# Eight-core attention and RWKV kernel: zero products ahead of the data, another load order, the residual as a product, root gates on GpSimd, the last gate by tanh

### What is the reference?

```python
# layer 0: attention, x = layernorm(softmax(q k^T * scale + mask) v @ Wo + bo + x) * gamma + beta
# layer 1:
xn = _ln(x, ln1_w, ln1_b)
sx = _token_shift(xn, state[:, i1])
xxx = jnp.tanh((xn + sx * maa_x) @ maa_w1).reshape(b, l, 5, 1, EXTRA_MAA)
...
w = jnp.exp(-jnp.exp(time_decay + jnp.tanh(x5[:, :, 1] @ decay_w1) @ decay_w2))
g = jax.nn.silu(x5[:, :, 4] @ Wg.T)
...
_, outs = jax.lax.scan(step, s0, xs)                  # s = a + w * s over 64 tokens
...
var = jnp.mean((a4 - m) ** 2, axis=-1, keepdims=True)
att = ((a4 - m) * jax.lax.rsqrt(var + EPS)).reshape(b, l, E) * gn_w + gn_b
x = x + att * g @ Wo.T
xn2 = _ln(x, ln2_w, ln2_b)
sx2 = _token_shift(xn2, state[:, i0])
xk = xn2 + sx2 * ffn_maa_k
xr = xn2 + sx2 * ffn_maa_r
rr = jax.nn.sigmoid(xr @ ffn_Wr.T)
kk = jnp.square(jax.nn.relu(xk @ ffn_Wk.T))
x = x + rr * (kk @ ffn_Wv.T)
```

### What was edited?

- GpSimd signals after the first tile of zeros is written, and TensorE runs five products of that tile (256 columns each, results never read) before its first wait for data.
- The q weights move from ScalarE's queue to SyncE's, behind the context and x of group 0 and ahead of those of group 1. TensorE's list then has the q projection and first score product of group 0 ahead of the projections of group 1.
- The residual of the RWKV part is added in PSUM by a product with the identity, in `wob`; VectorE's `res2` goes, its statistics read PSUM, and ScalarE copies the sum to `x2` (`x2f`).
- The multiplication by the root of the group norm (`gate`) moves from VectorE to GpSimd.
- The last gate, before an exponential, an addition of one, a logarithm and an exponential, becomes one tanh on ScalarE, with a table load, and a fused add and multiply on VectorE; the third feed-forward weight is halved once by GpSimd.
- The lists of all engines are reordered.

```diff
@@ -270,6 +270,7 @@
 
             load_c(0)
             load_x(0)
+            load_w0(AT["wq"], AT["wo"], "wq_in")
             load_c(1)
             load_x(1)
             load_w0(AT["wo"], AT["wo"] + W0_COLS["wo"], "wo_in")
@@ -548,6 +549,7 @@
                 for c in range(2):
                     mm(T[i]["bank"][3 - m][:, E:2 * E], half(T[i]["ggb"], c)[:, m * P:(m + 1) * P],
                        W["woo"].rearrange("p (c n) -> p c n", c=2)[:, c, :], c == 0, False)
+                mm(T[i]["bank"][3 - m][:, E:2 * E], C["ident"], tile(T[i]["x0"][:, :], m), False, False)
 
             def wo1(i, m):
 
@@ -584,28 +586,33 @@
 
             def fvmm(i, m):
                 pe.wait_ge(S["kk"], 2 * i + m + 1)
+                pe.wait_ge(S["fvh"], 1)
                 for c in range(2):
                     last = mm(of_bank(T[i], 3, m), tile(T[i]["krelu"], m)[:, c * P:(c + 1) * P],
                               W["fv"].rearrange("p (c n) -> p c n", c=2)[:, c, :], c == 0, c == 1)
                 last.then_inc(S["fv_mm"], 1)
 
 
-            def cleared(i):
+            def warm(i, n):
+
+                pe.wait_ge(S["warm"], 1)
+                for _ in range(n):
+                    mm(T[i]["bank"][3][:, 0:TOK], T[i]["xgd"][:, 0:P], T[i]["xgd"])
                 pe.wait_ge(S["zeros"], 1)
 
-            cleared(0); v_proj(0); k_proj(0); q_proj(0); k_proj(1); qk(0, 0); q_proj(1); qk(0, 1); tr(0, 0, 0)
-            v_proj(1); tr(0, 0, 1); qk(0, 2); pv(0, 0); tr(0, 1, 0); qk(0, 3); tr(0, 1, 1); qk(1, 0)
-            tr(0, 2, 0); pv(0, 1); tr(0, 2, 1); qk(1, 1); pv(0, 2); tr(0, 3, 0); centerw(0); tr(0, 3, 1)
-            tr(1, 0, 0); qk(1, 2); pv(0, 3); tr(1, 0, 1); wo(0, 0); wo(0, 1); tr(1, 1, 0); tr(1, 1, 1); pv(1, 0)
-            qk(1, 3); tr(1, 2, 0); tr1(0, 0); tr1(0, 1); pv(1, 1); tr(1, 2, 1); w1mm(0); tr(1, 3, 0); pv(1, 2)
+            warm(0, 5); v_proj(0); k_proj(0); q_proj(0); qk(0, 0); v_proj(1); k_proj(1); qk(0, 1); tr(0, 0, 0)
+            q_proj(1); tr(0, 0, 1); qk(0, 2); pv(0, 0); tr(0, 1, 0); qk(0, 3); tr(0, 1, 1); qk(1, 0)
+            tr(0, 2, 0); pv(0, 1); tr(0, 2, 1); qk(1, 1); tr(0, 3, 0); pv(0, 2); tr(0, 3, 1); tr(1, 0, 0)
+            qk(1, 2); pv(0, 3); tr(1, 0, 1); centerw(0); wo(0, 0); wo(0, 1); tr(1, 1, 0); pv(1, 0); tr(1, 1, 1)
+            qk(1, 3); tr(1, 2, 0); pv(1, 1); tr1(0, 0); tr1(0, 1); tr(1, 2, 1); w1mm(0); tr(1, 3, 0); pv(1, 2)
             tr(1, 3, 1); w2mm(0, 0); w2mm(0, 1); w2mm(0, 2); w2mm(0, 3); pv(1, 3); w2mm(0, 4); wo(1, 0)
             wo(1, 1); dec1(0); v1mm(0); k1mm(0); r1mm(0); tr1(1, 0); dec2(0); tr1(1, 1); vrep(0, 0); w1mm(1)
             vrep(0, 1); w2mm(1, 0); w2mm(1, 1); w2mm(1, 2); gmm(0); vrep(0, 2); w2mm(1, 3); v1mm(1); dec1(1)
-            vrep(0, 3); k1mm(1); r1mm(1); dec2(1); vrep(1, 0); w2mm(1, 4); wob(0, 1); vrep(1, 1); rukmm(0)
-            wob(0, 0); vrep(1, 2); gmm(1); acc(0, 0); vrep(1, 3); rukmm(1); acc(0, 1); varg(0, 0); wob(1, 0)
-            acc(1, 0); varg(0, 1); wob(1, 1); wo1(0, 0); acc(1, 1); varg(1, 0); varg(1, 1); wo1(0, 1); tr2(0, 0)
-            wo1(1, 0); wo1(1, 1); tr2(0, 1); fkmm(0, 0); frmm(0, 0); fvmm(0, 0); tr2(1, 0); frmm(0, 1)
-            tr2(1, 1); fkmm(0, 1); fkmm(1, 0); frmm(1, 0); fkmm(1, 1); frmm(1, 1); fvmm(0, 1); fvmm(1, 0)
+            vrep(0, 3); k1mm(1); r1mm(1); dec2(1); vrep(1, 0); w2mm(1, 4); rukmm(0); vrep(1, 1); wob(0, 1)
+            wob(0, 0); vrep(1, 2); gmm(1); acc(0, 0); acc(0, 1); vrep(1, 3); varg(0, 0); varg(0, 1); rukmm(1)
+            wob(1, 1); wob(1, 0); wo1(0, 0); acc(1, 0); acc(1, 1); tr2(0, 0); varg(1, 0); varg(1, 1); wo1(0, 1)
+            fkmm(0, 0); wo1(1, 0); tr2(0, 1); wo1(1, 1); frmm(0, 0); fvmm(0, 0); tr2(1, 0); frmm(0, 1)
+            tr2(1, 1); fkmm(0, 1); fkmm(1, 0); frmm(1, 0); fvmm(0, 1); fkmm(1, 1); fvmm(1, 0); frmm(1, 1)
             fvmm(1, 1)
 
         @block.vector
@@ -678,7 +685,7 @@
                 spread(i, m, 1, "x0", tile(T[i]["x0"][:, :], m), "st1", "mv1")
 
             def spread2(i, m):
-                spread(i, m, 2, "x2", tile(T[i]["x2"], m), "st2", "mv2")
+                spread(i, m, 2, "wo1_mm", T[i]["bank"][3 - m][:, E:2 * E], "st2", "mv2")
 
             def ugf(i, m):
 
@@ -702,6 +709,7 @@
                 normal(i, 1, m, T[i]["x0"][:, :], "rstd1", T[i]["xh1"], "xh1")
 
             def normal2(i, m):
+                dve.wait_ge(S["x2"], 2 * i + m + 1)
                 normal(i, 2, m, T[i]["x2"], "rstd2", T[i]["xh2"], "xh2")
 
             def shift1(i):
@@ -780,17 +785,6 @@
                 v.tensor_tensor(two(tile(T[i]["xhg"], m)), of_tile(T[i]["bank"][1][:, :], m), of_tile(T[i]["gg"], m), ALU.mult)\
                     .then_inc(S["xhg"], 1)
 
-            def gate(i, m):
-                dve.wait_ge(S["rstdg"], 4 * i + 2 * m + 2)
-                dve.wait_ge(S["xhg"], 2 * i + m + 1)
-                y = tile(T[i]["xhg"], m)
-                v.tensor_tensor(y, y, tile(T[i]["rstd2"], m), ALU.mult).then_inc(S["yg"], 1)
-
-            def res2(i, m):
-                dve.wait_ge(S["wo1_mm"], 2 * i + m + 1)
-                v.tensor_tensor(tile(T[i]["x2"], m), T[i]["bank"][3 - m][:, E:2 * E], tile(T[i]["x0"][:, :], m), ALU.add)\
-                    .then_inc(S["x2"], 1)
-
             def shift2(i, m):
                 dve.wait_ge(S["xn2"], 4 * i + 2 * m + 2)
                 dve.wait_ge(S["row2"], i + 1)
@@ -813,10 +807,10 @@
                 ffn_mix(i, m, "fmr", T[i]["xr"], "xr")
 
             def rkf(i, m):
-                dve.wait_ge(S["rrc"], 4 * i + 2 * m + 2)
+                dve.wait_ge(S["re"], 2 * i + m + 1)
                 dve.wait_ge(S["fv_mm"], 2 * i + m + 1)
-                v.tensor_tensor(tile(T[i]["rr"], m), tile(T[i]["rr"], m), of_bank(T[i], 3, m), ALU.mult)\
-                    .then_inc(S["rk"], 1)
+                v.scalar_tensor_tensor(tile(T[i]["rr"], m), tile(T[i]["rr"], m), 1.0, of_bank(T[i], 3, m), ALU.add,
+                                       ALU.mult).then_inc(S["rk"], 1)
 
             def outf(i, m):
                 dve.wait_ge(S["rk"], 4)
@@ -827,33 +821,32 @@
...
+            v.memset(eps[:, 3:4], 0.5)
...
-            k_ev(0); kbdf(0, 0); v_ev(0); k_ev(1); masked(0, 0, 0); maxf(0, 0, 0); masked(0, 0, 1)
-            maxf(0, 0, 1); masked(0, 1, 0); masked(0, 1, 1); maxf(0, 1, 0); kbdf(1, 0); maxf(0, 1, 1)
...
-            spread0(1, 0); spread0(1, 1); decp(0); ugf(1, 0); x0f(1, 0); spread1(1, 0); ugf(1, 1); x0f(1, 1)
-            normal1(1, 0); spread1(1, 1); normal1(1, 1); outer(0, 0); scan(0, 0); shift1(1); outer(0, 1)
-            mixes(1, 0); mixes(1, 1); mixes(1, 2); ggate(0); outer(0, 2); scan(0, 1); scan(0, 2); outer(0, 3)
-            scan(0, 3); outer(1, 0); scan(1, 0); outer(1, 1); bonusf(0); scan(1, 1); outer(1, 2); ggate(1)
-            scan(1, 2); outer(1, 3); bonusf(1); xhgf(0, 0); scan(1, 3); gate(0, 0); receive(1, 3); res2(0, 0)
-            xhgf(0, 1); spread2(0, 0); gate(0, 1); xhgf(1, 0); xhgf(1, 1); normal2(0, 0); gate(1, 0); res2(0, 1)
-            spread2(0, 1); gate(1, 1); shift2(0, 0); normal2(0, 1); mixk(0, 0); res2(1, 0); mixr(0, 0)
-            res2(1, 1); spread2(1, 0); spread2(1, 1); shift2(0, 1); normal2(1, 0); mixr(0, 1); normal2(1, 1)
-            mixk(0, 1); shift2(1, 0); mixk(1, 0); mixr(1, 0); shift2(1, 1); mixk(1, 1); rgatep(0, 0)
-            rgatep(0, 1); mixr(1, 1); rkf(0, 0); rgatep(1, 0); rgatep(1, 1); rkf(0, 1); rkf(1, 0); rkf(1, 1)
-            outf(1, 1)
+            v_ev(0); k_ev(0); kbdf(0, 0); masked(0, 0, 0); maxf(0, 0, 0); masked(0, 0, 1); maxf(0, 0, 1)
+            k_ev(1); masked(0, 1, 0); masked(0, 1, 1); maxf(0, 1, 0); v_ev(1); maxf(0, 1, 1); kbdf(1, 0)
...
+            mixes(1, 0); mixes(1, 1); ggate(0); mixes(1, 2); outer(0, 2); scan(0, 1); outer(0, 3); scan(0, 2)
+            scan(0, 3); outer(1, 0); scan(1, 0); outer(1, 1); bonusf(0); scan(1, 1); outer(1, 2); scan(1, 2)
+            ggate(1); xhgf(0, 0); outer(1, 3); xhgf(0, 1); scan(1, 3); bonusf(1); receive(1, 3); spread2(0, 0)
+            normal2(0, 0); xhgf(1, 0); xhgf(1, 1); shift2(0, 0); mixk(0, 0); spread2(0, 1); normal2(0, 1)
+            mixr(0, 0); spread2(1, 0); spread2(1, 1); shift2(0, 1); normal2(1, 0); mixr(0, 1); normal2(1, 1)
+            mixk(0, 1); shift2(1, 0); mixk(1, 0); mixr(1, 0); shift2(1, 1); mixk(1, 1); mixr(1, 1); rkf(0, 0)
+            rkf(0, 1); rkf(1, 0); rkf(1, 1); outf(1, 1)
@@ -914,6 +907,11 @@
                     s.activation(seqs_of_tile(now(T[i]["xn1"][:, :]), c, m), seqs(of_bank(T[i], 1, m)[:, c * P:(c + 1) * P]),
                                  ACT.Identity, bias=V("ln1b", c), scale=V("ln1w", c)).then_inc(S["xn1"], 1)
 
+            def x2f(i, m):
+
+                act.wait_ge(S["st2"], 2 * i + m + 1)
+                s.copy(tile(T[i]["x2"], m), T[i]["bank"][3 - m][:, E:2 * E]).then_inc(S["x2"], 1)
+
             def xn2f(i, m):
                 act.wait_ge(S["tr2_mm"], 2 * i + m + 1)
                 for c in range(2):
@@ -1058,11 +1053,10 @@
 
             def rexp(i, m):
```

(102 more changed lines are left out.)

### Where does the old version spend its time?

One profiled execution on the slowest core, in us unless ns is written; L12 is line 12 of the kernel. 1 busy time (PEld: TensorE's weight loads), 2 busy tenths in 40 slices (PEclk: granted clock), 3 DMA queues, 4 the chain that ended last, 5 costly groups with the idle time before them and its releaser, 6 DMA issues.

```text
span 121.1 us, 2411 instructions; the slowest of 8 cores (117.2 to 121.1 us)
## 1 busy us (share of the span) xinstructions
PE 107.3 (89%) x876; PEld 72.0 (59%) x876; DVE 91.4 (75%) x186; ACT 71.1 (59%) x181; POOL 70.7 (58%) x80
## 2 busy tenths in 40 slices
PE   0079999999998899989999999999999898999990
PEld 0076555545956567667875676665553464678960
DVE  0004278899969992488865999999999998999752
ACT  0400306697858997994969518355015846687980
POOL 8002867789999907039963399992999910000051
PEclk9999999999999999999999999999999999999999
DMA  2899979720000000000000000000000000000013
GB/s 59 198 309 291 329 221 302 255 78 4 5 3 3 5 0 3 5 0 0 0 0 5 0 0 0 0 0 5 0 0 0 0 0 3 3 0 5 0 43 130
DMA packets 3468, 6.86 MB, mean 57 GB/s; under 512 B 896, under 2 KB 1920, under 8 KB 3200
## 3 DMA queue, kind: packets, MB, share of 16 engines
q1 hardware_dynamic: 2736, 5.91, 16.4%
q10 hardware_dynamic: 720, 0.80, 2.7%
HBM read 6.18 MB, written 0.52 MB: 55 GB/s over the span
## 4 chain that ended last, share of the span: by engine, by line
PE 73%; ACT 9%; DVE 8%; DMA 5%; issue 2%; POOL 1%; DVEq 0%
PE bank L292 66%; PE bank L358 6%; DMA w_sb<-w 5%; ACT wide L878 2%; ACT wide L872 1%; DVE mid L698 1%; DVE mid L805 1%; DVE stat L670 1%; PE bank L395 1%; POOL wide L1111 1%; DVE mid L791 1%; DVE mid L798 1%; ACT mid L947 1%; ACT mid L1045 1%; ACT small L886 1%
## 5 line engine op out<-in xcount | busy, mean ns | idle before, releaser
L292 PE MATMUL bank<-mid,w_sb 128*128 128x256 f32 (+3 forms) x160 | 28.0, 358 | 0.7 <-ACT mid L947 0.7
L292 PEld LDWEIGHTS bank<-mid,w_sb 128*128 128x128 f32 (+2 forms) x160 | 21.5, 183 | 7.5 <-issue 4.2
L1111 POOL TENSOR_TENSOR wide<-wide,mx 128x512 f32<-128x512 f32 x16 | 16.8, 1064 | 5.8 <-DVE mx L652 5.8
L1192 POOL TENSOR_TENSOR wide<-small,wide 128x1024 f32<-128x1024 f32 x7 | 16.7, 2398 | 4.1 <-DVE wide L769 4.1
L769 DVE TENSOR_TENSOR_SCAN wide<-bank,wide 128x512 f32<-128x512 f32 x16 | 18.6, 1207 | 0.4
L292 PE MATMUL bank<-w_sb,mid 128*128 128x256 f32 x64 | 16.2, 386 | 0.3 <-DVE mid L787 0.2
L292 PE MATMUL bank<-w_sb,small 128*64 128x64 f32 (+1 forms) x80 | 7.1, 295 | 7.3 <-DMA w_sb<-w 6.8
L1210 POOL TENSOR_TENSOR mid<-mid,xn 128x512 f32<-128x512 f32 x8 | 9.8, 1225 | 6.1 <-DVE mid L736 5.8
L292 PEld LDWEIGHTS bank<-w_sb,mid 128*128 128x128 f32 x64 | 11.6, 190 | 2.9 <-DVE mid L787 0.8
L872 ACT ACTIVATE wide<-wide 128x512 f32<-128x512 f32 x16 | 9.8, 628 | 5.8 <-POOL wide L1111 5.7
L1179 POOL TENSOR_TENSOR mid<-mid 128x256 f32<-128x256 f32 x3 | 2.1, 730 | 18.9 <-DVE mid L818 18.9
(11 more groups left out here) (115 smaller groups left out, 184.3 us busy)
## 6 DMA issues: line engine op xcount, KB each, us to landing
w_sb<-w SPq DMA_DIRECT2D x1, 1536.0 KB, 18.8
w_sb<-w SPq DMA_DIRECT2D x1, 1120.0 KB, 14.5
small<-cT SPq DMA_DIRECT2D x2, 256.0 KB, 6.6
small<-xT SPq DMA_DIRECT2D x2, 256.0 KB, 7.7
xb<-xtok SPq DMA_DIRECT2D x2, 256.0 KB, 11.2
out<-mid SPq DMA_DIRECT2D x4, 128.0 KB, 1.7
rowv_sb<-rowv SPq DMA_DIRECT2D x1, 384.0 KB, 10.7
cst<-consts SPq DMA_DIRECT2D x1, 344.0 KB, 10.2
```

The lines of the kernel that those rows point to most:

```text
L292: return nc.tensor.matmul(out, lhsT, rhs, start=start, stop=stop, skip_group_check=True)
L1111: g.tensor_tensor(p, p, maxima(T[i], b, gp).unsqueeze(2).broadcast_to([P, KV, L]), ALU.subtract)\
L1192: g.tensor_tensor(a, for_both_columns(T[i]["r1"]), a, ALU.mult).then_inc(S["rsp"], 1)
```

### How fast was the old version?

| what | value |
|---|---|
| time, median of 3 runs | 122.41 us (121.96 to 122.71) |
| the profiled execution | 122.93 us, span of its slowest core (core 1) 121.1 us |
| spans of the eight cores | 117.2 to 121.1 us |
| busy on core 1 | TensorE 107.3 us (89%), VectorE 91.4 (75%), ScalarE 71.1 (59%), GpSimd 70.7 (58%) |
| granted TensorE clock on core 1 | 1.00 in every stretch |
| chain of work that ended last | TensorE 73%, ScalarE 9%, VectorE 8%, DMA 5% |
| load of the q weights (256 KB, ScalarE's queue) | issued at 1.18 us, landed 7.4 us after |
| first TensorE product | 6.78 us on core 1, 4.41 us on core 4 |
| busy on core 1 in 90 to 121 us | TensorE 26.55, VectorE 25.58, ScalarE 20.31, GpSimd 9.59 us |

### Faster or slower?

The kernel now needs 1.4% less time.

The changed kernel took 120.66 us (median of 4 runs, 120.15 to 122.81), against 122.19 us for the kernel before in the same comparison (121.96 to 122.71). The ratio is 0.9861, with a 95% interval of 0.9812 to 0.9911: 1.4% faster, 1.7 us. The ratio leaves out the slow execution of 122.81 us, in which one core (core 7, mean granted clock 0.986) ended 2.1 us after all others.

A forecast was written before the change was run, and what follows sets the result against it. The prediction took the kernel as bound by TensorE almost from first product to last (73% of the span). Its sum: 122.4 - 1.8 (start) - 0.5 (shorter path) + 0.7 (identity products) - 1.1 (tail) = 119.7 us, range 117.9 to 121.9.

The forecast's parts named there:

- the first products run at 0.6 of the later rate: Start, first v projection: its 32 records take 1.98 us, those of the second, later, 1.15 us.
- products of zeros move that slow stretch into the wait for the weights: Start: zeros from about 1 us on take over the slow stretch; 1.8 us counted for the start.
- the zeros end too early to help the slowest core: Start: zeros end near 5.4 us, 1.4 us before the data; with late q weights and fully paid identity products, 123.3 us.
- The two terms for the start: Slowest core: 0.8 us back on the v projection, up to 1.6 us on k and q, but not all.
- the new place of the q weights: Start: behind two other loads, the q weights land perhaps 1 us later than at 8.6 us.
- The shorter path to the first scores: Start: with group 1's projections behind the first scores, about 0.5 us more gained.
- The charge of 0.7 us for the four identity products: Tail, among the scans: TensorE gets 1.9 us of identity products, charged 0.7 us since VectorE is nearly as full.
- the 1.1 us for the shorter chains and new order of the tail: Tail: the shorter chains and the new order give back 1.1 us.
- the prediction's two terms: Tail: 1.1 us given back by shorter chains and new order, 0.7 us charged for the identity products.

The follow-up runs named there:

- second comparison: The unedited changed kernel, timed again in more rounds against the kernel before: 120.70 us, ratio 0.9922.

### Why was the prediction right, and which of its terms were off?

The prediction was 119.7 us with 117.9 to 121.9 as the range, and faster by over 1% as the likeliest outcome. Measured were 120.66 us and a ratio of 0.986, and in a second comparison 120.70 us and 0.992. Direction and range held, and the over 1% in the first comparison alone. The gain was 1.5 to 1.7 us at first, and 1.0 us in the second comparison, where 2.7 us were forecast.

The main cause of the gain is the products of zeros. Added alone to the kernel before they gave 2.1 us (119.91 us, ratio 0.982). The changed kernel without them was as slow as the kernel before (122.12 us, 0.9985), though the fall of the clock under point 5 has a part in that number.

1. The prediction said that the first products run at 0.6 of the later rate although the granted clock reads 1.00, and that products of zeros move that slow stretch into the wait for the weights. That was right. The 32 records of the first v projection took 1.97 or 1.98 us on every core of every profiled kernel without the zeros, and 1.15 us on most, at most 1.82 us, with them. The transfers at the start are no rival, since the DMA engines were as busy around the short records (share 0.98) as around the long ones. The Trainium skill ("TensorE: Matmul & The Clock Gate", section "What's actually happening") says that the array's default state is the lower clock and that activity releases it; the first and second v projection of one trace, 1.97 and 1.15 us, agree.

2. The prediction feared that the zeros end too early to help the slowest core, 1.4 us before its data. That did not happen: the core whose zeros ended 1.66 us ahead of its data ran its v projection in 1.15 us all the same. The two terms for the start, up to 0.8 and 1.6 us, were nearly earned in full by the zeros: 2.1 us.

3. The gain falls on the late cores, and they set the time. The k and v weights landed between 4.2 and 6.7 us, depending on the core. Of the kernel before, the core that began last needed 7.71 us from its first product to its first score product (6.78 to 14.49 us). With the zeros alone the core that began last needed 4.89 us (6.69 to 11.58 us). The early cores gained less (core 4 before 10.58, with the zeros 10.10 us), since they wait for the end of the zeros: on core 4 the weights were there at 4.3 us and the zeros ended at 5.3 us.

4. The first term that was mis-sized: the new place of the q weights. The prediction took 0.6 us off the gain for this and the early end of the zeros together. With the zeros and this load alone the kernel took 120.68 us, 0.990, so it costs 1.0 us: TensorE waits 0.4 to 1.3 us for the q weights, where with the zeros alone half the cores did not wait at all and the others at most 0.64 us. The faster products bring TensorE to the q projection sooner, so a later landing is paid at once. In the changed kernel without its zeros the place of this load made next to no difference (0.9985 with the new place, 0.9976 with the old one). The Trainium skill ("DMA: Bandwidth & Descriptors", section "Queues, rings and completion order") says that the transfer engines serve the queues in turn; a load that stands second on one queue then comes before one that stands third on the other. The rows agree: where TensorE waited for them, the q weights were there at 7.3 to 8.6 us when they stood second on ScalarE's queue, and at 7.9 to 9.4 us when they stood third on SyncE's.

5. The step that is missing from the prediction: the new lists leave TensorE idle for longer in one place, and its clock can fall there. TensorE was busy 2.5 of 4 us there; in the slowest core of the kernel before the emptiest such stretch between 34 and 58 us still held 2.75 us of work. With the zeros and the q weights on their old queue the changed kernel took 120.23 us, and in 5 of 6 executions one core had a mean granted clock of 0.981 to 0.986 and was the last. In the profiled one that core's clock fell to 0.50, the lower of its two levels (1.2 GHz), for some 3 us behind that stretch, and it needed 1.5 us more than its neighbours. On that one chip 18 of 26 executions of three kernels with the new lists had such a core (0.980 to 0.986), and none of 27 executions with the old lists. With five products of unused results in those waits no core showed it in 5 executions, and the kernel took 119.31 us, 0.977. So the waits cost about 1 us (0.985 against 0.977). That the filling cured it rests on a run on another chip, where the kernel with open waits was not run.

6. The shorter path to the first scores, 0.5 us in the prediction, came about as forecast. With the zeros, the q weights on their old queue and the waits filled, the latest first score product of a core started at 11.09 us, where with the zeros alone it was 11.58 us. The projection of 1.0 us that went out of this path had hidden a wait of 0.56 us for ScalarE's copy of q, which shows now, so the path is 0.4 to 0.5 us shorter and not 1.0 us.

7. The charge of 0.7 us for the four identity products was too high. Without them (the residual left out) the kernel took 120.87 us, beside 120.70 us with them, and the cores need 101.8 to 102.1 us from the first transpose to their end with or without them. They stand among the scans, and there the chain of waits of the kernel after runs through VectorE.

8. Most of the 1.1 us for the shorter chains and new order of the tail did not come. Cores whose clock stayed up need about 102.0 us on average from their first transpose to their end with the new lists, and 102.2 to 102.3 us with the old ones. So everything behind the first transpose gave 0.2 to 0.3 us, the identity products included, where the prediction's two terms (1.1 less 0.7) left 0.4 us. That these two errors nearly cancel is luck. From the last scan's end to the end of VectorE's last instruction it was 20.7 us before and is 20.3 us after. The two rows show the tail of the slowest core, before and then after (columns: the stretch, its length, busy us of PE, PEld, DVE, ACT, POOL, clock, DMA share, GB/s):

```profile
98.70:121.10 22.40, 18.36 (x101) 13.96 (x100) 16.88 (x52) 14.47 (x43) 2.14 (x3) 1.00 0.07 25
```

```profile
96.30:118.40 22.10, 18.18 (x108) 14.05 (x106) 13.60 (x41) 13.98 (x39) 3.66 (x5) 1.00 0.07 25
```

VectorE has 3.3 us less to do there, and the stretch is nearly as long as before; TensorE has the same 18 us. The first feed-forward product starts 2 us earlier, counted from the last scan's end (5.9 against 7.9 us), but products that stood ahead of it before now stand behind it. From there to the end the chain of waits is nearly all TensorE:

```profile
101.68 2.02 PE bank L293 x12
103.70 0.22 PE bank L566 x2
103.92 2.59 PE bank L293 x12
106.52 0.22 PE bank L566 x2
106.73 1.10 PE bank L293 x4
107.83 0.22 PE bank L566 x2
108.05 7.08 PE bank L293 x44
```

So the work taken from VectorE there does not stand on the path that ends last. No run changed the tail alone; this reading goes by the traces.

Put together, the zeros (2.1 us), the shorter path and tail (0.7 us, as 0.977 against 0.982 has it) and the load (1.0 us lost) give 1.8 us, near the 1.7 us of the first comparison, whose ratio holds no execution with a fall of the clock. In the second comparison 4 of 7 executions had a core with a mean clock of 0.981 to 0.986. They took 120.70 to 121.48 us, and the other three 120.54 to 120.66 us, so such falls explain a part of the step from 0.986 to 0.992. The rest stays open: the intervals of the ratios are 0.3 to 0.5% wide on either side, and on the chip of the second comparison the kernel before had cores with a low mean clock too.

### What carries over to other kernels?

Compare the same group of matmuls early and late in one trace: where 32 records take 1.98 us and later 1.15 us, idle products in the wait for the first data can be worth the difference, whatever the row of the granted clock says of the start. Change one thing at a time around such a gain: here a load moved to a later place ate half of it, and a reordered list left waits of up to 1 us, behind which the clock fell. After a reordering look at the clock and TensorE's busy time by stretch on every core, not on the slowest of one run alone, and count in several executions.

### What did the runs show of the hardware?

- The granted clock read 1.00 in 6.8 to 9 us on core 1 of the kernel before, while its products took 1.7 times as long as later. In the middle of the kernel the same column did show the fall, as 0.50.
- TensorE's clock fell to 0.50 for some 3 us behind 4 us of which it was busy 2.5 us, on one core in each of three profiled executions with the reordered lists. A mean clock of 0.981 to 0.986 marked such a core in 5 of 6 executions of one of these kernels, and in none of 5 once the waits were filled (3.6 of the 4 us busy). On the other cores of the same executions the same waits passed without a fall.
- The k and v weights landed at 4.2 to 4.9 us on some cores and at 5.9 to 6.7 us on others in the kernel before, with one of each kind in every pair of cores 0 and 1, 2 and 3, 4 and 5, 6 and 7; in the profiled execution of the kernel after the two kinds had changed places within the pairs.
